# Narrower layer products, even diagonal halves and a new order of fillers in a pair-interaction kernel

## The diff under test

Layer products (128 rows by 128 columns) become four products of 32 columns each; the third layer becomes four products of one column on 128 of the 512 batch columns each, so that y lies in four rows. The two products of a diagonal step, of 32 and 96 rows before, now take 64 rows each (the ownership of in-group pairs changes with it). The tables that place the fillers are new, with one of their own for the last slice; one-hot tiles are built at evenly spread steps; `zt` has 12 buffers for 10. In the tail the second layer takes its first three inputs before it waits for the fourth, and the third layer waits for each input singly.

```diff
-OWN = [(0, 2, 0), (0, 3, 0), (1, 0, 0), (2, 1, 0), (3, 1, 1), (3, 2, 1)]
+OWN = [(1, 0, 0), (0, 2, 0), (1, 3, 0), (3, 0, 1), (2, 1, 1), (3, 2, 1)]
+HALF = P // 2
-ZR = 10
+ZR = 12
-TURN_AT = {4: 7, 5: 12, 6: 18, 7: 25, 8: 31, 9: 42}
-NEXT_TURN_AT = 52
-MLP_AT = [(1, 7), (8, 12), (19, 25), (26, 31), (36, 39), (39, 42), (43, 45)]
-LOOKUP_AT = [(14, 18), (32, 36), (46, 50)]
+TURN_AT = {4: 7, 5: 13, 6: 19, 7: 26, 8: 34, 9: 42}
+LAST_TURN_AT = {4: 7, 5: 13, 6: 19, 7: 26, 8: 34, 9: 39}
+NEXT_TURN_AT = 53
+MLP_AT = [(1, 7), (14, 19), (20, 26), (35, 42), (43, 46), (46, 49), (49, 51)]
+LAST_MLP_AT = [(1, 7), (8, 13), (14, 19), (20, 26), (27, 30), (30, 34), (36, 38)]
+LOOKUP_AT = [(8, 13), (27, 34), (50, 53)]
 FIRST_LOOKUP_AT = [(14, 18), (36, 40), (46, 50)]
-FIRST_HOT_AT = [2, 4, 6, 8, 10, 12, 15, 16, 18, 20, 22, 24, 26, 28, 37, 38, 39, 40, 41, 42, 43, 44, 47, 48]
-HOT_AT = [2, 4, 6, 8, 10, 12, 15, 16, 18, 20, 22, 24, 26, 28, 33, 34, 35, 37, 39, 41, 43, 45, 47, 48]
-EARLY_AT = 46
+EARLY_AT = [40, 42, 44, 46, 48, 50]
...
+def hots_at(s, kts):
+    used = [j for j in range(NJ) for _ in lookups_at(s, j, kts)]
+    return [min(used[n], max(used[n - OR] + 1 if n >= OR else 0, n * NJ // len(used))) for n in range(len(used))]
...
 def early_at(s, j):
-    return [j - EARLY_AT] if s == NS - 1 and 0 <= j - EARLY_AT < KT - 1 else []
+    return [k for k in range(KT - 1) if s == NS - 1 and EARLY_AT[k] == j]
...
-        yrow = sb("yrow", [1, N], F32)
+        yrow = sb("yrow", [P, P], F32)
...
-                    nc.scalar.activation(yrow[:], src[0:1], ACT.Copy).then_inc(done, 1)
+                    nc.scalar.activation(yrow[:], src[:, 0:P], ACT.Copy).then_inc(done, 1)
...
-            act.dma_start(out[NS - 1], yrow[:]).then_inc(y_stored, 16)
+            act.dma_start(out[NS - 1], yrow[0:P:D]).then_inc(y_stored, 16)
...
-                    nc.tensor.matmul(ring[:, u % RING, 1], wres[3 * D:P, j], eT[3 * D:P, e], start=True, stop=True)
-                    mm = nc.tensor.matmul(ring[:, u % RING, 0], wres[0:3 * D, j], eT[0:3 * D, e], start=True, stop=True)
+                    for h in range(2):
+                        mm = nc.tensor.matmul(ring[:, u % RING, h], wres[h * HALF:(h + 1) * HALF, j],
+                                              eT[h * HALF:(h + 1) * HALF, e], start=True, stop=True)
                     mm.then_inc(u_ready, 1)
...
-                    w, x, dst = w3c[:, k:k + 1], h2[:, k], dst[0:1]
-                return nc.tensor.matmul(dst, w, x, start=(k == 0), stop=(k == MLP_K[t] - 1))
+                    for a in range(GS):
+                        mm = nc.tensor.matmul(dst[a * D:a * D + 1, 0:P], w3c[:, k:k + 1], h2[:, k, a * P:(a + 1) * P],
+                                              start=(k == 0), stop=(k == MLP_K[t] - 1))
+                    return mm
+                for a in range(GS):
+                    mm = nc.tensor.matmul(dst[a * D:(a + 1) * D], w[:, a * D:(a + 1) * D], x,
+                                          start=(k == 0), stop=(k == MLP_K[t] - 1))
+                return mm
...
-            for t in range(NM):
-                if t == H1 // P:
-                    pe.wait_ge(last_taken, H1 // P)
-                elif t == NM - 1:
-                    pe.wait_ge(last_taken, NM - 1)
-                for k in range(0 if t else KT - 1, MLP_K[t]):
+            for t in range(H1 // P):
+                for k in range(0 if t else KT - 1, KT):
                     mm = mlp(NS - 1, t, k, last_dst(t))
                 mm.then_inc(last_ready, 1)
+            pe.wait_ge(last_taken, H1 // P - 1)
+            for t in range(H1 // P, NM - 1):
+                for k in range(H1 // P - 1):
+                    mlp(NS - 1, t, k, last_dst(t))
+            pe.wait_ge(last_taken, H1 // P)
+            for t in range(H1 // P, NM - 1):
+                mlp(NS - 1, t, H1 // P - 1, last_dst(t)).then_inc(last_ready, 1)
+            for k in range(H2 // P):
+                pe.wait_ge(last_taken, H1 // P + k + 1)
+                mm = mlp(NS - 1, NM - 1, k, last_dst(NM - 1))
+            mm.then_inc(last_ready, 1)
```

More of the change, by code:

```diff
@@ L48 @@
 FIRST_TURN_AT = {g: ROW[g] - 2 for g in range(OHG, NG)}
-TURN_AT = {4: 7, 5: 12, 6: 18, 7: 25, 8: 31, 9: 42}
-NEXT_TURN_AT = 52
-MLP_AT = [(1, 7), (8, 12), (19, 25), (26, 31), (36, 39), (39, 42), (43, 45)]
-LOOKUP_AT = [(14, 18), (32, 36), (46, 50)]
+TURN_AT = {4: 7, 5: 13, 6: 19, 7: 26, 8: 34, 9: 42}
[4 more added lines that the diff above has]
+LOOKUP_AT = [(8, 13), (27, 34), (50, 53)]
 FIRST_LOOKUP_AT = [(14, 18), (36, 40), (46, 50)]
-FIRST_HOT_AT = [2, 4, 6, 8, 10, 12, 15, 16, 18, 20, 22, 24, 26, 28, 37, 38, 39, 40, 41, 42, 43, 44, 47, 48]
-HOT_AT = [2, 4, 6, 8, 10, 12, 15, 16, 18, 20, 22, 24, 26, 28, 33, 34, 35, 37, 39, 41, 43, 45, 47, 48]
-EARLY_AT = 46
+EARLY_AT = [40, 42, 44, 46, 48, 50]
 def turns_at(s, j):
-    table = TURN_AT if s else FIRST_TURN_AT
+    table = FIRST_TURN_AT if s == 0 else LAST_TURN_AT if s == NS - 1 else TURN_AT
     found = [(s, g) for g in table if table[g] == j]
@@ L69, in mlp_at @@
         return []
-    return [(t, k) for t, (a, b) in enumerate(MLP_AT) for k in range(MLP_K[t])
+    spread = LAST_MLP_AT if s == NS - 1 else MLP_AT
+    return [(t, k) for t, (a, b) in enumerate(spread) for k in range(MLP_K[t])
             if a + k * (b - a) // MLP_K[t] == j]
@@ L117, in build @@
     assert all(v == kts[i // GS] * PV for i, v in enumerate(vocab[:OHG * GS]))
-    assert len(HOT_AT) == OHSTEPS
     nth = misc_order(kts)
@@ L295, in _ @@
             for s in range(NS):
+                hot_steps = hots_at(s, kts)
                 for j in range(NJ):
                     multiply(s, j)
-                    for n in range(OHSTEPS):
-                        if s < NS - 1 and (HOT_AT if s else FIRST_HOT_AT)[n] == j:
+                    for n, at in enumerate(hot_steps):
+                        if at == j:
                             build_hot(s + 1, n)
@@ L369, in _ @@
                                 act.wait_ge(misc_taken, nth["mlp", s - 1, t] + 1)
-                                act.dma_start(out[s - 1], yrow[:]).then_inc(y_stored, 16)
+                                act.dma_start(out[s - 1], yrow[0:P:D]).then_inc(y_stored, 16)
                     for g, k in lookups_at(s, j, kts):
@@ L590 @@
     scratch = nc.dram_tensor("scratch", (noh * B,), F16, kind="Internal").ap()
-    out = nc.dram_tensor("y", (NS, 1, N), F32, kind="ExternalOutput").ap()
+    out = nc.dram_tensor("y", (NS, GS, P), F32, kind="ExternalOutput").ap()
     build(nc, vocab, ap["ids_oh"], ap["ids_g"], ap["ctxT"], ap["w_pairs"], ap["w1"], ap["w2"], ap["vecs"],
```

## The computation

```python
# 40 fields, batch 2048, 32 values a row; 780 pairs of fields
e = jnp.stack([tbl_0[ids[:, 0]], ..., tbl_39[ids[:, 39]]], axis=1)   # (2048, 40, 32)
vi, vj = e[:, I, :], e[:, J, :]                                      # all pairs i < j
z = jnp.einsum('bke,kef,bkf->bk', vi, W, vj)                         # W (780, 32, 32)
h = jnp.concatenate([z, dense_ctx], axis=1)                          # 780 + 16
h = jnp.maximum(h @ W_top1 + b_top1, 0.0)                            # 512
h = jnp.maximum(h @ W_top2 + b_top2, 0.0)                            # 256
y = h @ W_top3                                                       # 1
```

## Where the time went without the edit

| what | value |
|---|---|
| median of 3 | 776.43 us |
| profiled execution: its time / its span | 776.17 / 774.4 us |
| TensorE busy | 730.0 us (94%), granted clock 0.998 |
| VectorE busy | 545.6 us (70%) |
| GpSimd busy | 440.4 us (57%), none after 596 us |
| from 230 to 413 us: TensorE / VectorE busy | 182.06 / 135.51 us |
| from 50 to 200 us: TensorE waits for VectorE | 9.7 us in 24 waits |
| whole span: `make` off the diagonal waits for VectorE | 13.5 us in 37 waits |
| last layer products, first start to the end of the span | 742.46 to 774.4 us |
| last slice's layer 1 ends / layer 2 starts | about 761.0 / 762.39 us |

### Profiler output for the unedited kernel

One profiled execution on the slowest core, in us unless ns is written; L12 is line 12 of the kernel. 1 busy time (PEld: TensorE's weight loads), 2 busy tenths in 40 slices (PEclk: granted clock), 3 DMA queues, 4 the chain that ended last, 5 costly groups with the idle time before them and its releaser, 6 DMA issues.

```text
span 774.4 us, 11291 instructions
## 1 busy us (share of the span) xinstructions
PE 730.0 (94%) x4800; PEld 208.6 (27%) x4800; DVE 545.6 (70%) x503; ACT 67.0 (9%) x103; POOL 440.4 (57%) x452
## 2 busy tenths in 40 slices
PE   0699998999999999999999999999999999999998
PEld 0232222222222322322222322222322222222233
DVE  1868889898676777778667777777856676776710
ACT  2200000000000000010000000001000000001011
POOL 6777777777777777777777777777770000000000
PEclk9999999999999999999999999999999999999999
DMA  6950000000220000000050000000000000000000
GB/s 166 302 149 14 14 14 14 14 13 14 65 45 14 14 14 14 14 14 14 14 98 14 14 15 14 14 14 14 15 14 2 1 1 1 0 1 1 1 1 0
DMA packets 23696, 22.58 MB, mean 29 GB/s; under 512 B 7971, under 2 KB 22051, under 8 KB 23518
## 3 DMA queue, kind: packets, MB, share of 16 engines
q1 hardware_dynamic: 8768, 12.71, 6.4%
q0 software_dynamic: 14336, 7.37, 5.8%
q10 hardware_dynamic: 542, 1.77, 0.6%
HBM read 21.77 MB, written 0.06 MB: 28 GB/s over the span
## 4 chain that ended last, share of the span: by engine, by line
PE 87%; DVE 8%; DMA 3%; issue 2%; ACT 1%; DVEq 0%
PE ring L419 24%; PE zbank L445 23%; PE misc L460 15%; PE misc L394 8%; DVE prod L282 6%; PE ring L425 5%; PE ring L424 5%; PE ring L460 3%; PE misc L403 2%; DVE hot L272 1%; DMA scratch<-idhalf 1%; DMA idb<-scratch 1%; PE zbank L440 1%; DMA idraw<-ids_oh 0%; DVE zt L258 0%
## 5 line engine op out<-in xcount | busy, mean ns | idle before, releaser
L282 DVE TENSOR_TENSOR prod<-ring,eT 128x1024 f32<-128x1024 f32 x400 | 472.9, 1220 | 172.6 <-PE ring L419 124.1
L248 POOL DMA_INDIRECT enat<-table,idx x448 | 440.2, 982 | 139.5 <-issue 136.2
L445 PE MATMUL zbank<-prod,con 128*32 128x512 f32 x1600 | 237.6, 602 | 0.5 <-DVE prod L282 0.2
L419 PE MATMUL ring<-eT,wres 32*128 32x512 f32 x1440 | 205.3, 640 | 13.5 <-DVE prod L282 13.5
L419 PEld LDWEIGHTS ring<-eT,wres 32*128 32x128 f32 x1440 | 56.2, 182 | 167.0 <-DVE prod L282 110.0
L394 PE MATMUL misc<-hot,tsplit 125*32 125x512 bf16 x1152 | 72.9, 393 | 25.9 <-DVE hot L272 24.4
L460 PE MATMUL misc<-zt,w1s 128*128 128x512 f32 x182 | 95.3, 624 | 0.7 <-ACT zt L323 0.7
L272 DVE TENSOR_SCALAR hot<-idb,con 125x2048 bf16<-125x2048 f16 x96 | 72.6, 772 | 10.0 <-DMA idb<-scratch 10.0
L445 PEld LDWEIGHTS zbank<-prod,con 128*32 128x32 f32 x1600 | 38.5, 108 | 131.9 <-issue 71.5
L394 PEld LDWEIGHTS misc<-hot,tsplit 125*32 125x32 bf16 x1152 | 28.5, 99 | 79.4 <-issue 41.2
L460 PEld LDWEIGHTS misc<-zt,w1s 128*128 128x128 f32 x182 | 30.0, 188 | 59.8 <-issue 56.0
(11 more groups left out here) (25 smaller groups left out, 65.0 us busy)
## 6 DMA issues: line engine op xcount, KB each, us to landing
enat<-table,idx POOLq DMA_INDIRECT x448, 2.3
idb<-scratch SPq DMA_DIRECT2D x12, 512.0 KB, 10.6
w1s<-w SPq DMA_DIRECT2D x1, 1792.0 KB, 14.6
prod<-small ACTq DMA_DIRECT2D x3, 500.0 KB
wres<-w_pairs SPq DMA_DIRECT2D x1, 640.0 KB, 12.0
wres<-w_pairs SPq DMA_DIRECT2D x1, 576.0 KB, 10.8
wres<-w_pairs SPq DMA_DIRECT2D x1, 512.0 KB, 11.5
w2s<-w SPq DMA_DIRECT2D x1, 512.0 KB, 15.5
```

The lines of the kernel that those rows point to most:

```text
L248: pool.indirect_dma_start(out=enat[:, g - OHG, t, f * D:(f + 1) * D], out_offset=None, in_=tables[g * GS + f], in_offset=bass.IndirectOffs ...
L282: nc.vector.tensor_tensor(prod[:, u % PR], ring[:, u % RING], e_d, ALU.mult).then_inc(multiplied, 1)
L419: mm = nc.tensor.matmul(ring[:, (u + a // 2) % RING, a % 2], wres[a * D:(a + 1) * D, j], eT[a * D:(a + 1) * D, e], start=True, stop=True)
L445: mm = nc.tensor.matmul(zbank[a * D:(a + 1) * D], pick, prod[:, (u + a // 2) % PR, a % 2], start=fresh, stop=last, skip_group_check=True)
```

## Measured

Change in run time: -5.7%.

The kernel after takes 731.7 us (median of 4, 729.85 to 732.34) against 775.41 us before: ratio 0.9432, 95% interval 0.9406 to 0.9459. It is 44 us faster; the forecast was 59 us, so 15 us of it are missing.

A forecast was written before the change was run, and what follows sets the result against it. TensorE was taken as the bound, busy 730.0 of 774.4 us. Gains of 42, 18, 3 and 3 us made 66; less 4 and 3 us for waits, 59, giving 717 us, range 707 to 732.

The forecast's parts named there:

- Diagonals: Diagonal steps on TensorE: two 64-row products run side by side, 1.05 us less in each of 40 steps, 42 us.
- 4 taken back for slice 0: Slice 0, without layers to fill: TensorE already waits for VectorE, so 4 us of the shorter diagonals' gain is lost.
- Layers: Layer products as column products: some 0.2 us less at each of roughly 93 places between other work, 18 us.
- Tail: The 32 us tail: the 1.4 us wait ahead of layer 2 goes, layer 3 and copy shrink by about 2; 3 us.
- Layer 3: Last layer at 128 columns: about 0.5 us less per product, 3 us.
- Waits for VectorE outside slice 0: TensorE's waits for VectorE in the other slices: 3 us taken back from the gain.
- no new bound is reached: VectorE's total, near 136 us a slice, stays below TensorE's 163, so VectorE does not become the bound.
- the way to the other side: 64-row products still in turn, four weight loads in series, 0.3 us more on 146 products: about 800 us; slower, chance 0.03.

## Looking back

### Why the prediction was right on the shapes and 15 us too low

The main cause of the measured outcome: TensorE's own list got shorter. Two 64-row products run side by side where a 32-row and a 96-row product ran in turn (with this alone 775.73 to 740.21 us), and layer products of 32 columns stand beside the sums of the same shape (with this alone 775.73 to 761.32 us). Together, with the old tables, they gave 54.0 us, more than the whole change (44 us). The rest of the change lost 14 us by building the first one-hot tile of slices 1 and 2 too early, and won 4 us elsewhere.

- **Diagonals: forecast 42 us less, at 1.05 us in each of 40 steps, with 4 taken back for slice 0.** The mechanism was right: 1.06 us per step for 2.11. With this alone it measured 35.5 us. The size was off because the 1.05 us was read from a step with column sums behind it. In 22 of the 40 steps a full product of 128 rows follows; the 96-row product took 0.96 us to its start, two 64-row products take 1.06, and two full layer products behind them take 1.92 for 1.81: about 4.5 us in all. Slice 0 gave back 2.0 us and not 4 (9.6 of 11.6 us), 0.8 of it in waits for VectorE. The Trainium skill, "TensorEngine Tiling (Array Packing)", Tiling Modes, lists row tiles of 32, 64 and 128 rows, with two tiles of 64. The trace agrees: 96 rows overlapped nothing, and ahead of a full layer product they showed no change of shape (0.96 us against 1.05 to 1.06 ahead of column products).
- **Layers: forecast 18 us, at some 0.2 us in each of 93 places.** With this alone it measured 14.4 us. Each pair of layer product and sums did lose 0.21 us, at 72 of 87 places; behind a 96-row diagonal product, at the other 15, nothing was gained (2.80 us for 2.77), as the old layer product had no change of shape ahead of it. The Trainium skill, "TensorEngine Tiling (Array Packing)", Key Properties, says that a change of tiling mode drains the engine. The traces agree: a layer product ahead of sums of its own shape takes 0.88 us for 1.06, and the sums 0.97 for 1.00.
- **Tail: forecast 3 us.** From the marker of the last slice (its product on the dense inputs) to the end it took 32.3 us for 34.7, 2.4 us less. The wait ahead of layer 2 was put at 1.4 us; TensorE's idle time there was 0.78.
- **Layer 3: forecast 3 us; the new tables: nothing but the waits below.** A third-layer product and the sums behind it take 1.39 us for 1.81. With the one-hot tiles moved later, the whole change is 4.1 us below the two shapes with the old tables: 2.3 of it is the tail, some 0.5 us in each of slices 1 and 2 and 1.3 in slice 3 the rest, less differences in start-up. No run parts the third layer from the tables. The tables also brought a wait: they put a lookup right behind the last third-layer product, and it waits 0.40 us for ScalarE to empty the bank.
- **Waits for VectorE outside slice 0: forecast 3 us, with the sentence that no new bound is reached. This step failed.** I compared totals (VectorE 136 us of a 163 us slice), and totals were nearly right: slice 1 without the stall takes 167.3 us with VectorE busy 132.9. What I did not follow was the order within VectorE and its one DMA. The even spread puts the first one-hot tile behind step 0; the ids for it are loaded only once the slice before has been summed, and were asked for at 195.07 us when VectorE had been ready since 193.94. VectorE stood 6.85 us, and TensorE 4.26; at the start of slice 2 TensorE stood 4.97. With the first four tiles behind steps 4 to 7 and nothing else changed, the kernel took 717.65 us instead of 731.7: 14.05 us. Of this 9.2 us is TensorE's idle time and about 4.3 the half clock behind it, 2.35 and 1.98 us by the lengths of the groups that follow; together 13.6.

That last term accounts for nearly all that is missing: 3 us forecast, and 14 more measured in two places. Two things were luck. The time lies 0.3 us inside the range of 707 to 732 us, and two of the four executions (732.09 and 732.34 us) above it; nothing in the range stood for such a stall. And the other terms together come out near the forecast (58.1 us without the stall, 59 forecast) because errors cancel: diagonals gave 35.5 us for 38 and layers 14.4 for 18, but both together gave 4.1 us more than apart.

Of the way to the other side, that the 64-row products still run in turn and that four weight loads cost 0.3 us more on each of 146 layer products, neither came: 1.06 us for a diagonal step, and 0.88 us for a layer product in four against 0.86 for a whole one back to back. Its sum was off as well: 0.3 us on 146 products is 44 us, some 820 us and not 800.

The rows that could have warned stand in the timeline of the kernel before: with its first tile behind step 2, VectorE already waited for the same DMA, 0.61 us in slice 1 and 2.44 in slice 2.

```profile
210.72 0.88 DVE L272 TENSOR_SCALAR hot<-idb,con 125x2048 bf16<-125x2048 f16 x1 [0.61 <-DMA idb<-scratch]
```

There was no slack ahead of that tile to move it into.

### What to carry to other kernels

When filler work of an in-order engine is spread evenly, look for each item at what feeds it, and place none ahead of the landing of its input: VectorE, busy 76% of the slice, still stopped TensorE. When products of different array shapes alternate, read their cost from start to start, and group the same shapes; here two halves of 64 rows cost half of what 96 and 32 rows did (1.06 us for 2.11). Compare like stretches of the two traces by a marker: slices 1 and 2 gained 8 us where slice 3 gained 15.4, and that named the place of the loss.

### What the hardware showed that was not expected

An idle stretch of 4 to 5 us cost about half as much again. TensorE idled 4.26 us; the granted clock was 0.78 on average over that stretch, 0.50 (1.2 of 2.4 GHz) over the next 4.33 us though TensorE was busy in all of it, and 0.92 over the 3.80 us behind. The Trainium skill, "TensorE: Matmul & The Clock Gate", The HAM clock gate, says that the throttled clock is the default and that activity releases it; the trace agrees: the clock fell while TensorE stood and came back while it worked. With the idle stretch taken away the clock was 1.00 there.

The loads of the ids go out three at a time, 512 KB each. The first landed no later than 5.7 and 6.5 us after its issue at the two stalls, where VectorE began the tile (195.07 to 200.80, 369.17 to 375.62); in the kernel before it was 5.6 and 7.4 us. So a tile that VectorE reaches as the load is asked for stops it for about that long each time.
